# Attention of a decoder layer: side work cut into pieces and spread over both gaps of a head step

### What is the reference?

```python
x = x + _L0_attn_ref(_layernorm(x))          # its last product, out @ W_out, is done in the attention part
...
qh = (q @ Wq + bq).reshape(B, LQ, HEADS, D_K).transpose(0, 2, 1, 3)   # q = layernorm(x); B 8, LQ 224, HEADS 16, D_K 32
...
scores = jnp.einsum('bhqd,bhkd->bhqk', qh, kh) * scale
attn = jax.nn.softmax(scores, axis=-1)
out = jnp.einsum('bhqk,bhkd->bhqd', attn, vh)
concat = out.transpose(0, 2, 1, 3).reshape(B, LQ, D_MODEL)
return concat @ Wo + bo
...
rh = jax.nn.gelu(x @ rW1 + rb1, approximate=False)                    # x = layernorm(x + attention)
router_logits = rh @ rW2 + rb2
```

### Which lines change?

The long projections are cut into quarters or halves, and these, the queries, the turned normalised rows and the hidden layer are dealt out over both gaps of the steps; the queries move from steps 9 to 12 to steps 8 and 9, their reload from step 13 to step 10. The inverse of the sums is cut in two and their use moved one step on. The bias of the residual is added in step 13, from a buffer that was stored in step 10. Square roots and the rounding of queries stand ahead of the step's exponentials on ScalarE, and the two square roots lie in different steps. The second turned norm and the hidden layer alternate between banks by other rules than before. Before the first batch, the weights of later work, the second batch's gated input and the values are loaded behind the first queries.

The core of the diff (in the lists of VectorE and TensorE the removed lines, which stand in the kernel before, are left out as well):

```diff
             load_keys(0)
-            load_g(1)
-            for dst, src in ((bor[:], bo.partition_broadcast(P)), (wo[:], rows(Wo)), (rb1c[:], rb1), (rw1[:], rows(rW1)),
-                             (rw2[:], rows(rW2)), (rb2r[:], rb2.partition_broadcast(P))):
-                sp.dma_start(dst, src).then_inc(rest_loaded, 16)
-            for j in range(KC):
-                load_values(j)
+            sp.dma_start(bor[:], bo.partition_broadcast(P)).then_inc(bo_loaded, 16)
...
-                if sl == 4 and it >= 0 and among(a + 1, B):
+                if sl == 5 and it >= 0 and among(a + 1, B):
                     load_g(a + 1)
-                if sl == 8 and among(c, B):
+                if sl in (8, 9) and among(a, B):
+                    for j in (2 * sl - 16, 2 * sl - 15):
+                        store_queries(a, j)
+                if sl == 10 and among(a, B):
+                    load_queries(a)
+                if sl == 10 and among(c, B):
                     sp.wait_ge(x2_done, 2 * c + 2)
                     sp.dma_start(x2_d[c], xb[:, c % 2]).then_inc(x2_stored, 16)
                     sp.wait_ge(xn_done[1], 2 * c + 2)
                     sp.dma_start(xn_d[c], xn[1][:]).then_inc(xn_stored, 16)
-                if 9 <= sl < 9 + KC and among(a, B):
-                    store_queries(a, sl - 9)
-                if sl == 13 and among(a, B):
-                    load_queries(a)
-                    if a == 0:
-                        load_keys(1)
-                    if a + 1 < B:
-                        load_x(a + 1)
+                if it == -1 and sl == 10:
+                    load_keys(1)
+                    load_g(1)
+                    for j in range(KC):
+                        load_values(j)
+                if sl == 14 and among(a + 1, B):
+                    load_x(a + 1)
+                if it == -1 and sl == 11:
+                    for dst, src in ((wo[:], rows(Wo)), (rb1c[:], rb1), (rw1[:], rows(rW1)), (rw2[:], rows(rW2)),
+                                     (rb2r[:], rb2.partition_broadcast(P))):
+                        sp.dma_start(dst, src).then_inc(rest_loaded, 16)
...
             def with_bias(b):
                 if b == 0:
-                    pool.wait_ge(rest_loaded, 16 * N_REST)
+                    pool.wait_ge(bo_loaded, 16)
...
             for it, sl, s in steps():
-                if sl == 10 and among(it + 1, B):
+                if sl == 13 and among(it + 1, B):
                     with_bias(it + 1)
                 if among(s - LAG, STEPS):
...
+            def inverse_sums(J, i):
+                dve.wait_ge(sums_mm, J + 1)
+                cols = slice(i * TT, (i + 1) * TT)
+                nc.vector.reciprocal(rinv[:, cols], ps[:, PV_BANK, L + i * TT:L + (i + 1) * TT]).then_inc(rinv_done, 1)
+
...
-                dve.wait_ge(sums_mm, J + 1)
-                nc.vector.reciprocal(rinv[:], ps[:, PV_BANK, L:2 * L]).then_inc(rinv_done, 1)
-                dve.wait_ge(rinv_done, J + 1)
+                dve.wait_ge(rinv_done, 2 * J + 2)
...
             for it, sl, s in steps():
                 a, c, last = it + 1, it - 1, it - 2
...
+                J = (s - SUM_LAG) // 4
+                inverse, combine = among(J, B * KC) and sl % 4 == 0, among(J, B * KC) and sl % 4 == 1
+                if it == 1 and sl == 0:
                     dve.wait_ge(rest_loaded, 16 * N_REST)
                 if among(s, STEPS):
                     negative_max(s, 0)
+                if combine and sl != 9:
+                    outputs(J)
+                if combine and sl == 9:
+                    inverse_sums(J, 1)
                 if among(a, B):
...
+                    if sl == 2:
+                        residual1(a, 0)
+                    if sl == 5:
+                        residual1(a, 1)
+                    if sl == 6:
+                        normalise(a, 0, 0)
+                    if sl == 8:
+                        low_queries(a, 0)
                 if among(c, B):
...
+                    if sl == 8:
+                        statistics(c, 1, 1)
+                    if sl == 9:
+                        normalise(c, 1, 0)
+                    if sl in (11, 13, 14, 15):
+                        hidden(c, {11: 0, 13: 3, 14: 5, 15: 7}[sl])
+                if sl == 9 and among(a, B):
+                    low_queries(a, 2)
                 if among(s, STEPS):
                     negative_max(s, 1)
...
+                if inverse:
+                    inverse_sums(J, 0)
+                    if sl != 8:
+                        inverse_sums(J, 1)
+                if combine and sl == 9:
+                    outputs(J)
+                if sl == 5 and among(last, B):
+                    logits(last)
+                if among(a, B):
+                    if sl == 2:
+                        statistics(a, 0, 0)
+                    if sl == 5:
+                        statistics(a, 0, 1)
+                        variance(a, 0)
+                if among(c, B):
+                    if sl in (6, 7):
+                        residual2(c, sl - 6)
+                    if sl == 7:
+                        statistics(c, 1, 0)
+                    if sl == 8:
+                        variance(c, 1)
+                    if sl == 9:
+                        normalise(c, 1, 1)
+                    if 11 <= sl < 15:
+                        hidden(c, {11: 1, 12: 2, 13: 4, 14: 6}[sl])
+                if among(a, B):
+                    if sl == 6:
+                        normalise(a, 0, 1)
+                    if sl in (8, 9):
+                        low_queries(a, 2 * sl - 15)
...
             for it, sl, s in steps():
                 a, c, last = it + 1, it - 1, it - 2
+                if sl == 6 and among(a, B):
+                    deviation(a, 0)
+                if sl == 9 and among(c, B):
+                    deviation(c, 1)
+                if sl in (8, 9) and among(a, B):
+                    high_queries(a, 2 * sl - 16)
                 if among(s - LAG, STEPS):
                     exponentials(s - LAG)
                 if sl == 0 and among(last, B):
                     gelu(last)
-                if sl == 7:
-                    if among(a, B):
-                        deviation(a, 0)
-                    if among(c, B):
-                        deviation(c, 1)
-                if sl == 8:
-                    for w, b in ((0, a), (1, c)):
-                        if among(b, B):
-                            for u in range(2):
-                                turned_norm(b, w, u)
-                if 9 <= sl < 9 + KC and among(a, B):
-                    high_queries(a, sl - 9)
+                if sl == 7 and among(a, B):
+                    turned_norm(a, 0, 0)
+                if sl == 10 and among(c, B):
+                    turned_norm(c, 1, 1)
                 if s % 2 == 0 and among((s - 2) // 2, STEPS // 2):
                     turned_max((s - 2) // 2)
+                if among(a, B):
+                    if sl == 7:
+                        turned_norm(a, 0, 1)
+                    if sl in (8, 9):
+                        high_queries(a, 2 * sl - 15)
+                if sl == 9 and among(c, B):
+                    turned_norm(c, 1, 0)
 
...
+            def project(b, u, quarter):
+
+                if quarter == 0:
                     if u == 0:
                         pe.wait_ge(g_loaded, 16 * (b + 1))
                     if b >= 3:
                         pe.wait_ge(rh_pre, RC * batches(b - 2))
                     if u == 1 and b >= 1:
                         pe.wait_ge(q_low, KC * b)
...
+                for c in range(2 * quarter, 2 * quarter + 2):
                     ins = nc.tensor.matmul(ps[0:TT, (BANK5, BANK6)[u]], gT[:, c, u * TT:(u + 1) * TT], wout[:, c],
                                            start=(c == 0), stop=(c == CC - 1))
...
+                if quarter == 3:
                     ins.then_inc(out_mm, 1)
...
             for it, sl, s in steps():
                 a, c, last = it + 1, it - 1, it - 2
...
+                if it == 1 and sl == 0:
                     pe.wait_ge(rest_loaded, 16 * N_REST)
                 if among(s, STEPS):
                     scores(s, 0)
+                if sl in (8, 9) and among(a, B):
+                    queries(a, 2 * sl - 16)
                 if among(s - LAG, STEPS):
                     turned_scores(s - LAG)
                 if among(a, B):
                     if sl < 4:
...
+                        project(a, sl // 2, sl % 2 * 2)
+                    if sl == 7:
+                        turn_norm(a, 0, 0)
+                if sl in (4, 5) and among(last, B):
+                    logits(last, sl - 4)
                 if among(c, B):
...
+                    if sl == 6:
+                        end_project(c, 1, 0)
+                    if sl == 10:
+                        turn_norm(c, 1, 1)
+                    if 11 <= sl < 15:
+                        hidden(c, {11: 1, 12: 2, 13: 4, 14: 6}[sl])
```

(113 more changed lines are left out.)

18 lines of the change are left out of this document (2 added, 16 removed).

### What does the profiler show before the change?

One profiled execution on the slowest core, in us unless ns is written; L12 is line 12 of the kernel. 1 busy time (PEld: TensorE's weight loads), 2 busy tenths in 40 slices (PEclk: granted clock), 3 DMA queues, 4 the chain that ended last, 5 costly groups with the idle time before them and its releaser, 6 DMA issues. The chain is left out here.

```text
span 2879.5 us, 39077 instructions
## 1 busy us (share of the span) xinstructions
PE 2473.2 (86%) x14340; PEld 2008.1 (70%) x14340; DVE 1437.5 (50%) x1906; ACT 1206.4 (42%) x2619; POOL 1287.2 (45%) x868
## 2 busy tenths in 40 slices
PE   7999499999999946888889899871789989998991
PEld 6777388888888824465566566551678888888881
DVE  7614699999999924455455445533111212121213
ACT  4254477777777502243343333422233333333330
POOL 2323377777777703444454444534390180018004
PEclk9999699999999977899998989885899999999995
DMA  4338856666665454454454443307331130002025
GB/s 117 112 103 243 229 168 193 192 201 200 200 185 170 132 177 89 106 116 96 104 116 98 96 107 92 89 14 265 110 114 40 40 128 29 15 29 81 29 66 160
DMA packets 252357, 349.32 MB, mean 121 GB/s; under 512 B 36610, under 2 KB 176834, under 8 KB 251058
## 3 DMA queue, kind: packets, MB, share of 16 engines
q1 hardware_dynamic: 232866, 293.06, 36.4%
q0 software_dynamic: 12768, 43.52, 4.7%
q10 hardware_dynamic: 6576, 10.82, 1.0%
HBM read 215.97 MB, written 131.35 MB: 121 GB/s over the span
## 5 line engine op out<-in xcount | busy, mean ns | idle before, releaser
L764 POOL TENSOR_TENSOR s_hc<-s_h,s_Cc 128x896 f32<-128x896 f32 x256 | 495.4, 1940 | 204.3 <-DVE s_h L869 118.1
L869 DVE TENSOR_TENSOR_SCAN s_h<-s_decay,s_ub 128x928 f32<-128x928 f32 x256 | 527.5, 2080 | 11.5 <-ACT s_decay L799 2.8
L907 PE MATMUL s_yps<-s_hc,s_ident 128*128 128x224 f32 x2048 | 431.5, 354 | 1.1 <-POOL s_hc L764 1.1
L1125 POOL TENSOR_TENSOR t_part<-t_pT 125x672 f32<-125x672 f32 x128 | 206.2, 1611 | 432.3 <-ACT t_pT L1268 431.9
L799 ACT ACTIVATE s_decay<-s_dt,s_A 128x224 f32<-128x224 f32 x1024 | 388.0, 470 | 18.3 <-DVE s_h L869 18.3
L1807 DVE TENSOR_TENSOR e_hl<-e_ps,e_hh 128x256 fp32r<-128x256 f32 x256 | 108.9, 426 | 572.4 <-ACT e_ps L1853 572.4
L907 PEld LDWEIGHTS s_yps<-s_hc,s_ident 128*128 128x128 f32 x2048 | 369.8, 191 | 2.1 <-POOL s_hc L764 1.4
L1155 DVE TENSOR_REDUCE t_nmax<-t_ps 112x1 f32<-112x752 f32 x256 | 239.7, 936 | 184.8 <-PE t_ps L1336 184.3
L1268 ACT ACTIVATE t_pT<-t_ps 125x448 f32<-125x448 f32 x384 | 181.2, 544 | 316.9 <-PE t_ps L1360 300.1
L1879 PE MATMUL e_ps<-e_xTh,e_w1h 128*128 128x256 f32 x1024 | 293.3, 286 | 22.8 <-DVE e_xTl L1799 22.8
L1852 ACT ACTIVATE e_hh<-e_ps,e_b 128x256 fp32r<-128x256 f32 x256 | 122.0, 476 | 420.8 <-PE e_ps L1881 420.6
(11 more groups left out here) (206 smaller groups left out, 4354.9 us busy)
## 6 DMA issues: line engine op xcount, KB each, us to landing
s_ut<-ut_d SPq DMA_DIRECT2D x192, 128.0 KB, 3.3
e_stage<-in_L_ffn_We POOLq DMA_DIRECT2D x24, 1024.0 KB, 5.8
t_k<-kh_d SPq DMA_DIRECT2D x64, 375.0 KB, 6.4
xs_d<-s_zero SPq DMA_DIRECT2D x30, 512.0 KB, 3.3
ut_d<-a_x SPq DMA_DIRECT2D x32, 448.0 KB, 5.6
s_Cc<-cs_d SPq DMA_DIRECT2D x8, 1792.0 KB, 9.6
kh_d<-s_kh SPq DMA_DIRECT2D x32, 375.0 KB, 2.6
kl_d<-s_kl SPq DMA_DIRECT2D x32, 375.0 KB, 2.7
```

The lines of the kernel that those rows point to most:

```text
L764: nc.gpsimd.tensor_tensor(hc[:, u % 2, k], h[:, u % 2, k, :, 2:SLOT], Cc[:, b % 2, k], ALU.mult).then_inc(hc_done, 1)
L869: nc.vector.tensor_tensor_scan(h[:, u % 2, k].rearrange("p n t -> p (n t)"), decay[:, u % 2, k].rearrange("p n t -> p (n t)"), ub[:, s % 2 ...
L907: ins = nc.tensor.matmul(yps[:, u % 2, 0:L], ident[:], hc[:, u % 2, :, n], start=(n == 0), stop=(n == NS - 1))
L1125: nc.gpsimd.tensor_tensor(part[:], p[:, 0:3], p[:, 3:6], ALU.add).then_inc(sum_step, 1)
```

### What were the times without the change?

| | us |
|---|---|
| median of 3 runs (range) | 2893.19 (2891.23 to 2899.47) |
| the profiled execution | 2881.34 |
| its span in the profile | 2879.5 |
| TensorE busy, all of the span | 2473.2 (86%) |
| VectorE, ScalarE, GpSimd busy | 1437.5, 1206.4, 1287.2 |
| attention: first and last score product start | 1094.1, 1891.7 |

### Did it help?

Run time went down by 3.9%.

The changed kernel takes 2781.97 us (median of 4 runs, 2773.20 to 2786.85) against 2894.39 us before (4 runs): the ratio is 0.9614, with a 95% interval of 0.9586 to 0.9642.

A forecast was written before the change was run, and what follows sets the result against it. TensorE was taken to set the pace in attention, busy 88.81 of 99 us per batch. From 2893 us, 50 (7 per batch over some seven batches) and 12 before the first batch came off: about 2830 us, between 2795 and 2866.

The forecast's parts named there:

- Idle time of TensorE: In attention, TensorE idles about 10 us per batch; the change takes back 2.5 us plus about 4 of the other 7.7.
- half of the other waits: In attention, TensorE's score products wait for the maximum; pieces in the second gap win back about 4 of 7.7 us per batch.
- The slow products: In attention, value products behind the wait for the maximum run at a lower clock (4.71 us); about 1 us per batch returns.
- The first batch: Ahead of the first batch, issuing query stores before other loads removes most of a 15 us wait; 12 us counted as gain.
- The head of each batch: At a batch's first score product, TensorE waits 2.53 us for late-reloaded queries; reloading three steps earlier saves 2.5 us per batch.
- The other side: In steps with side work, VectorE's pieces delay the maximum, costing 9 us per batch; about 2906 us, chance of slower 0.06.

### Why the prediction had the direction and not the size

The main cause of the measured gain of 112 us is the steady state of attention, 15.2 us per batch (103.1 to 88.0), and it has two equal halves: TensorE's idle time fell by 7.6 us per batch, and its busy time for the same work by another 7.6 us, because its granted clock went from 0.93 to nearly 1.00. With the pieces of the first projection put back into one gap alone, a batch took 5.9 us more (3.2 idle, 2.7 busy) and the kernel 2823.4 us; with the router's small products put back into one run alone, 5.1 us more (3.4 of it busy) and 2803.6 us. The two together stand for 11 of the 15 us if they add up, which was not tried; the rest was not taken apart.

- **Idle time of TensorE, near in total and not in its parts.** The prediction took back the 2.5 us at the head of a batch and half of the other waits, 6.5 us per batch in all. Measured: 7.6 us, which comes about otherwise. The waits for the maximum fell nearly whole, from 8.4 to 0.6 us per batch, and not by half, as pieces such as a quarter of a projection now run in the second gaps while VectorE reduces. The wait at the head was 1.8 us on average and went. Waits for TensorE's own side work (the remaining part of the queries, the turned rows, the hidden layer) grew from 0.6 to 2.9 us. That the total is so near is in part luck.
- **The slow products, the step that failed.** The prediction put about 1 us per batch on products that run at a lower clock. The runs showed 7.6 us. Over seven batches this term alone is some 46 us short (an estimate, 7 x 6.6), where the whole gain was 49 us larger than forecast. Its one row for this price was a group of value products that took 4.71 us (2.48 in the changed kernel), where the mean clock of the whole batch was in hand. The clock's stretches stand at 0.50 or at 1.00, so 0.91 over 99 us means 2 x 0.09 x 99 = 18 us at half rate, which cost about 9 us (an estimate). For the four batches measured, 0.93 over 103.1 us gives about 7 us, and 7.6 us came back. The prediction also tied the lower clock to waits; with the router's small products joined it fell although TensorE waited for nothing.
- **How the clock is held, not seen.** The prediction did not say what holds the clock up. The two parts that seemed to cause its falls (small products in a row; VectorE's statistics ahead of the maximum), changed alone in the kernel before, left it at 0.91 to 0.92 in three of four batches (0.97 in the other) and gave 0.4%. With either the second gaps of the first projection emptied or the small products joined in the changed kernel, the clock fell in each of four batches: so each of the two is needed. The Trainium skill, "TensorE: Matmul & The Clock Gate", section "A second HAM failure mode: psum-queue depth-cycling", tells of a kernel whose short idle gaps between groups of products made the clock swing between its two rates. By that rule, the trace agrees: with 33 waits for the maximum in four batches, 1.0 us each on average, the clock fell to 0.50 in each batch; with 8 of them, 0.3 us each, it fell once in four. The fall behind the joined products came without such gaps.
- **The first batch, wrong.** The prediction counted 12 us for stores of queries ahead of other loads, after a wait for the second batch's input. The first scores did start 17 us earlier relative to the part's first load, as TensorE no longer waits 15 us for the stores, but by the fourth head step the two kernels were level (95.2 and 94.5 us). The input cost 6.9 us, as foreseen in kind; the rows of x, now issued behind values and weights, cost 12.7 us and were not foreseen. With both issued ahead of the keys and values that step came 18.5 us earlier, and the attention part was 13.2 us shorter (the time of 2767.7 us is not clearly below the 2782.0 of the change).
- **The head of each batch: the wait went, but the cause named for it was wrong.** The prediction held that the first product of a batch waits for the late reload of its queries. In the trace of the kernel before, the queries had landed at 1483.9, TensorE ran out of work at 1488.9, the keys of the batch had landed at 1491.33, and the product started at 1491.42: it waited for the keys, which were issued behind the queries and the rows of x. With the reload put back to step 13 in the changed kernel no later batch waited for queries, and the 2790.0 us are not clearly above the change. In the change the rows of x go behind the keys and the queries are computed earlier; which of the two brings the keys in time was not tried.
- **The other side, VectorE's pieces delaying the maximum, did not come.** With its residual and statistics put back between two maxima, in a step whose second gap holds the value products, the kernel took 2778.0 us: no cost. The 2906 us given for this side do not follow from its terms either: 9 us lost and 7 won per batch over seven batches, and 12 us won at the head, make about 2895 us.

### What carries over to other kernels?

Where two engines alternate, cut the side work so that a piece stands in each gap: the piece hides the other engine's turn, and here VectorE's work between its maxima then cost nothing where the gap was filled. Before you price such a change, read the mean granted clock of the stretch. In this kernel it stood at 0.50 or 1.00, so what is missing to 1.00, doubled, is the time at half rate, and where TensorE is busy half of that time can be won besides the idle time. When loads are reordered on one queue, follow every load that moved back, not only the one that moved ahead. And where a wait has no name in the profile, compare the landing times of all the loads that the code waits for, before one of them is called the cause.

### What did the runs show of the hardware?

The clock fell to 0.50 while TensorE was busy without a break, behind 3.4 us of products with four columns, in four of four batches. With 1.65 us of them in each of two steps and a quarter of a projection between, it fell there in one batch of four; with that quarter moved away, in four of four.

An operation of VectorE can be held up by work of GpSimd for longer than it takes itself. In one batch of the changed kernel the addition of the residual's bias on GpSimd, moved to step 13, met the last operation of the attention's output on VectorE, which takes 0.34 us elsewhere:

```profile
1343.99 2.49 POOL L1147 TENSOR_TENSOR t_xb<-t_xt,t_bor 112x512 f32<-112x512 f32 x2 [1.53 <-issue]
1344.28 2.34 DVE L1229 TENSOR_SCALAR t_oT<-t_o,t_bvc 128x224 f32<-128x224 f32 x1
...
1347.03 1.78 PE L1492 MATMUL t_ps<-t_xnT,t_rw 128*128 128x224 f32 x8 [1.55 <-DVE t_rh L1210]
```

It took 2.34 us and ended about when GpSimd's two additions did (1346.62 and 1346.48), and TensorE waited 1.55 us for the hidden layer behind it. In the next batch the additions began 0.15 us behind that operation's start, and it took 0.34 us. The Trainium skill, "SBUF — State Buffer", section "SBUF: two separate sides", says that GpSimd and certain operations of VectorE use one shared pair of ports, which the one that starts first holds for its whole instruction while the other is blocked. By that rule, the trace agrees in which of the two was held up; that the ports are the cause was not tested, and here VectorE was held through both additions.
